# Flamingo gated block: both up-projections of the last pair of tiles ahead of the down-projections of the pair in front

## Chip, cores and metric

The kernel runs on one core of one Trainium2 chip, as one program. The metric is the device time of one execution in microseconds (us), lower is better. TensorE (PE) does the matmuls, VectorE (DVE) and ScalarE (ACT) read their results from PSUM, GpSimd (POOL) works on SBUF alone, and SyncE (SP) issues every DMA.

## What is computed

For 16 sequences of 112 tokens (1792 tokens, width 512) a gated cross-attention is followed by a gated feed-forward network whose weights are rounded to -1, 0, 1 and whose activations are rounded to 8 bits with a scale of their own for each token.

```
def act_quant(x):
    scale = 127.0 / jnp.clip(jnp.max(jnp.abs(x), axis=-1, keepdims=True), EPS)
    return jnp.clip(jnp.round(x * scale), -128.0, 127.0) / scale
def bitlinear(x, w):
    return jnp.einsum('bsd,hd->bsh', act_quant(x), weight_quant(w))
...
x = x + jnp.tanh(g_xattn[0]) * _L0_xattn_ref(_layernorm(x), ...)
h = jax.nn.silu(bitlinear(x, w1)) * bitlinear(x, w3)      # x: layernorm of the line above, h: 1408 wide
x = x + jnp.tanh(g_ffn[0]) * bitlinear(h, w2)
```

## The kernel before

The first half of the program (up to about 280 us) is the attention, in 8 groups of two sequences. The second half is the feed-forward network on 14 tiles of 128 tokens, in 7 pairs: tile (i, u) has the pair number i from 0 to 6 (PAIRS is 7) and the side u of 0 or 1, and nearly every buffer and semaphore has two sides. Each engine has its own program, written out by hand, and runs it in order; engines meet at semaphores alone.

A tile (i, u) goes through these steps:

- SP turns the quantised input by a DMA transpose (`turn_x`, into `xqT`).
- PE does the up-projection `up(i, u)`: 24 matmuls in three column pieces j of 512, 512 and 384, each piece into two banks (`UP[j]`, for w1 and for w3). There is one set of these banks for all tiles, so piece j of a tile waits until the tile in front has been read from it (`h_ok[j]`), and signals `ab_mm[j]`.
- ACT does three SiLUs (`silu`, L563). DVE multiplies by the other product (`hidden`, L800, which signals `h_ok[j]`), takes the largest magnitude in two parts (`h_max`, L807) and makes the scale (`h_scale`, L811 to L815, which signals `hmul_ok`).
- ACT rounds in two halves (`round_h`, L574), POOL writes them as `hq` (`quant_h`, L392), and SP turns each half into `hqT` (`turn_h`, L315, signals `hT_in`). `turn_h(i, u)` first waits until the down-projection of tile (i - 1, u) has read `hqT` (`w2_mm[u]`).
- PE does the down-projection `down(i, u)`, 11 matmuls into the bank `Y_BANK[u]`, after a wait for `y_ok[u]`, that is for the result of tile (i - 1, u), which lies in the same bank. DVE then makes the output (`result(i, u)`, L837, signals `y_ok[u]`), and SP stores it (`store_y`, L319). `y_scale` (L818) makes the factor that the next `result` of its side uses.

PE's order is up(i, 0), down(i - 1, 0), up(i, 1), down(i - 1, 1). DVE's `tile(i, u)` has the steps of gating first and `result(i - 1, u)` after them.

The last tile (6, 1) doesn't go by DMA: POOL quantises its first half and DVE its second (`quant_last`, L828 and L831), PE transposes them into the free banks 4 and 5 (`transpose_end`, L1069), and ACT and DVE copy them to `hqT` (`end_copy`, L569 and L823). PE starts down(6, 0) before these transposes and ends it between them:

```
down_part(0, range(0, 8))
transpose_end(0)
down_part(0, range(8, FC)).then_inc(w2_mm[0], 1)
transpose_end(1)
pe.wait_ge(y_ok[1], PAIRS - 1)
pe.wait_ge(end_a, 1)
down_part(1, HC[0])
```

Of the kernel before, what the change touches and what calls it, by code (L numbers as in the profile page):

```python
# [21 lines left out]
PAIRS = NT // 2  # L22
# [8 lines left out]
def flamingo_kernel(nc, x, ctxT, ctx, g_xattn, g_ffn, wqT, wkT, wvT, woT, wffn, out, o_dram):  # L31
# [14 lines left out]
    with keep:  # L46
# [6 lines left out]
        def sems(name, n=2):  # L53
            return [sem(f"{name}{i}") for i in range(n)]
# [110 lines left out]
        w2_mm, y_ok, y_out = sems("w2_mm"), sems("y_ok"), sems("y_out")  # L165
# [452 lines left out]
        def _(dve):  # L618
# [163 lines left out]
            def x_dequant(u):  # L782
                V.tensor_scalar(xdq[:, u, :], wdq[:, 0:2], c["xclip"](u), None, ALU.mult).then_inc(xdq_ok[u], 1)

            def x_scale(i, u):
                r = rstd2[:, bass.ds(2 * i + u, 1)]
                dve.wait_ge(xc_ok[u], i + 1)
                V.tensor_reduce(c["xamax"](u), xc[:, u, :], AX, ALU.max, apply_absolute_value=True).then_inc(xamax_ok[u], 1)  # L788
                dve.wait_ge(xamax_ok[u], i + 1)
                V.tensor_scalar(c["xclip"](u), c["xamax"](u), r, EPS, ALU.mult, ALU.max).then_inc(xinv_ok[u], 1)  # L790
                dve.wait_ge(xinv_ok[u], 2 * i + 1)
                V.reciprocal(c["xinv"](u), c["xclip"](u)).then_inc(xinv_ok[u], 1)
                dve.wait_ge(xinv_ok[u], 2 * i + 2)
                V.tensor_scalar(c["xmul"](u), c["xinv"](u), 127.0, r, ALU.mult, ALU.mult).then_inc(xmul_ok[u], 1)  # L794

            def hidden(i, u, j):
                a, n = HCH[j]
                dve.wait_ge(silu_ok[u], 3 * i + j + 1)
                dve.wait_ge(xdq_ok[u], i + 1)
                V.scalar_tensor_tensor(out=hid[:, u, a:a + n], in0=UP[j][1][:, 0:n], scalar=xdq[:, u, 1:2],  # L800
                                       in1=hid[:, u, a:a + n], op0=ALU.mult, op1=ALU.mult).then_inc(h_ok[j], 1)

            def h_max(i, u, part):
                for j in ((0, 1), (2,))[part]:
                    dve.wait_ge(h_ok[j], 2 * i + u + 1)
                a = slice(0, 1024) if part == 0 else slice(1024, F)
                V.tensor_reduce(hamax[:, u, part:part + 1], hid[:, u, a], AX, ALU.max, apply_absolute_value=True).then_inc(hamax_ok[u], 1)  # L807

            def h_scale(i, u):
                dve.wait_ge(hamax_ok[u], 2 * i + 2)  # L810
                V.tensor_scalar(c["hclip"](u), hamax[:, u, 0:1], hamax[:, u, 1:2], EPS, ALU.max, ALU.max).then_inc(hclip_ok[u], 1)  # L811
                dve.wait_ge(hclip_ok[u], i + 1)
                V.reciprocal(c["hinv"](u), c["hclip"](u)).then_inc(hinv_ok[u], 1)
                dve.wait_ge(hinv_ok[u], i + 1)
                V.tensor_scalar(c["hmul"](u), c["hinv"](u), 127.0, None, ALU.mult).then_inc(hmul_ok[u], 1)  # L815

            def y_scale(u):
                V.tensor_scalar(c["ydq"](u), c["hclip"](u), wdq[:, 2:3], None, ALU.mult).then_inc(ydq_ok[u], 1)  # L818

            def end_copy():  # L820
                dve.wait_ge(end_mm[1], 1)
                dve.wait_ge(w2_mm[1], PAIRS - 1)
                V.tensor_copy(hqT[:, 1, 6:FC, :], END_PS[1]).then_inc(end_b, 1)  # L823

            def quant_last(i, u):
                a = HALVES[1]
                dve.wait_ge(hmul_ok[u], i + 1)
                V.tensor_scalar(hid[:, u, a], hid[:, u, a], c["hmul"](u), MAGIC, ALU.mult, ALU.add).then_inc(last_r, 1)  # L828
                dve.wait_ge(last_r, 1)
                dve.wait_ge(hT_in[1][u], 16 * i)  # L830
                V.tensor_scalar(hq[:, u, a], hid[:, u, a], -MAGIC, None, ALU.add).then_inc(last_q, 1)  # L831

            def result(i, u):
                dve.wait_ge(w2_mm[u], i + 1)
                dve.wait_ge(ydq_ok[u], i + 1)
                dve.wait_ge(y_out[u], 16 * i)
                V.scalar_tensor_tensor(out=yb[:, u, :], in0=Y_BANK[u][:, :], scalar=c["ydq"](u),  # L837
                                       in1=x1[:, bass.ds(2 * i + u, 1), :].rearrange("p a d -> p (a d)"),
                                       op0=ALU.mult, op1=ALU.add).then_inc(y_ok[u], 1)

            def tile(i, u, first=False, after=True, more=True, last=False):
                hidden(i, u, 0)
                hidden(i, u, 1)
                h_max(i, u, 0)
                hidden(i, u, 2)
                h_max(i, u, 1)
                h_scale(i, u)
                if last:
                    quant_last(i, u)
                if after:  # L850
                    x_dequant(u)
                if more:
                    x_scale(i + 2, u)
                if not first:
                    result(i - 1, u)
                    dve.wait_ge(y_ok[u], i)
                if not last:
                    y_scale(u)
# [34 lines left out]
            moments(NT - 2, NT)  # L893
            deviations(4, NT, 2)
            tile(0, 0, first=True)
            tile(0, 1, first=True)
            tile(1, 0)
            tile(1, 1)
            with dve.Fori(2, PAIRS - 2) as i:
# [1 line left out]
                tile(i, 1)  # L901
            tile(PAIRS - 2, 0, more=False)
            tile(PAIRS - 2, 1, more=False)
            tile(PAIRS - 1, 0, after=False, more=False)
            tile(PAIRS - 1, 1, after=False, more=False, last=True)
            end_copy()
            result(PAIRS - 1, 0)
            y_scale(1)
# [4 lines left out]
        def _(pe):  # L913
            def products(dst, pairs):

                for n, (a, b) in enumerate(pairs):
                    ins = nc.tensor.matmul(dst, a, b, start=(n == 0), stop=(n == len(pairs) - 1))  # L917
                return ins
# [121 lines left out]
            def up(i, u, first=False):  # L1040
                pe.wait_ge(xqT_in[u], 16 * i + 16)
                for j, (a, n) in enumerate(HCH):
                    if first and j == 2:
                        for s in x1_ok:
                            pe.wait_ge(s, PAIRS)
                    if not first:
                        pe.wait_ge(h_ok[j], 2 * i + u)
                    products(UP[j][0][:, 0:n], [(xqT[:, u, c, :], WQ[:, c, a:a + n]) for c in range(DC)])
                    products(UP[j][1][:, 0:n], [(xqT[:, u, c, :], WQ[:, 4 + c, a:a + n])
                                                for c in range(DC)]).then_inc(ab_mm[j], 1)  # L1050

            def down_part(u, chunks):
                for c in chunks:
                    ins = nc.tensor.matmul(Y_BANK[u][:, :], hqT[:, u, c, :], w2q[:, c, :], start=(c == 0), stop=(c == FC - 1))  # L1054
                return ins

            def down(i, u, first=False):
                pe.wait_ge(hT_in[0][u], 16 * i + 16)
                if not first:
                    pe.wait_ge(y_ok[u], i)  # L1060
                down_part(u, HC[0])
                pe.wait_ge(hT_in[1][u], 16 * i + 16)
                down_part(u, HC[1]).then_inc(w2_mm[u], 1)
# [11 lines left out]
            down(0, 0, first=True)  # L1075
            up(1, 1)
            down(0, 1, first=True)
            with pe.Fori(2, PAIRS) as i:
                up(i, 0)
                down(i - 1, 0)  # L1080
                up(i, 1)
                down(i - 1, 1)
            pe.wait_ge(hT_in[0][0], 16 * PAIRS)
            pe.wait_ge(hT_in[1][0], 16 * PAIRS)
            pe.wait_ge(y_ok[0], PAIRS - 1)
# [41 lines left out]
```

## Time and profile before

| | |
|---|---|
| time, median of 3 runs | 405.23 us (403.99 to 406.71) |
| the profiled execution | 404.11 us, its span 402.3 us |
| granted clock, mean | 0.999 |
| busy share of the span | PE 95%, DVE 59%, ACT 48%, POOL 49% |
| feed-forward stage | about 292 us to the end |

The span goes from the first to the last instruction of the trace; the execution's own time is 1.81 us above it. All positions below are us from the start of the span. A busy PE is not PE at its peak, since matmuls overlap; the time from the start of one stretch of matmuls to the start of the next is read instead. SPq is SP's issue queue, not the transfer itself.

### The profile page before, as it was taken

To read this page: it belongs to the slowest core of one execution; us is meant where nothing else is said; L and a number is where in the kernel's file an instruction comes from. 1 tells how busy PE (TensorE), PEld (TensorE's weight loads), DVE (VectorE), ACT (ScalarE), POOL (GpSimd) and SP (SyncE) were. 2 spreads that over 40 slices of the span, in tenths; PEclk is the share of its full clock that TensorE was granted. 3 is DMA by queue.
4 is the path that set the end of the run, shared out by engine and by line. 5 is a ranking of instruction groups with operands and counts; after the bars stand their busy time and mean duration, and the time that the engine had idled before them with its cause. 6 is when DMAs were issued, how large, how long until landed. Compare 5 with 4: busy or idle time off the path is not lost.

```text
span 402.3 us, 6676 instructions
## 1 busy us (share of the span) xinstructions
PE 382.0 (95%) x2192; PEld 288.8 (72%) x2201; DVE 238.9 (59%) x480; ACT 193.8 (48%) x286; POOL 195.7 (49%) x134
## 2 busy tenths in 40 slices
PE   2997999999999999999999999999987999999985
PEld 2985988988988888978978978888743444444432
DVE  5568568267145235334343153677877989999684
ACT  4433243244243577687787333232147465563631
POOL 1679784955865855865856800002205344352310
PEclk9999999999999999999999999999999999999999
DMA  7858798695535656956943624555102455445352
GB/s 245 314 191 304 253 369 279 183 346 173 137 143 191 220 207 200 308 188 227 340 169 100 222 93 144 156 201 186 25 15 55 103 93 111 114 93 119 89 120 82
DMA packets 46359, 71.49 MB, mean 178 GB/s; under 512 B 28804, under 2 KB 29828, under 8 KB 45956
## 3 DMA queue, kind: packets, MB, share of 16 engines
q1 hardware_dynamic: 46340, 71.25, 55.6%
q8 instruction: 10, 0.16, 0.2%
q14 instruction: 9, 0.07, 0.0%
HBM read 57.38 MB, written 7.34 MB: 161 GB/s over the span
## 4 chain that ended last, share of the span: by engine, by line
PE 67%; DVE 16%; issue 9%; ACT 4%; DMA 2%; DVEq 1%; POOLq 0%; SPq 0%; ACTq 0%
PE bank L917 62%; DVE hid L800 5%; DVE hamax L807 2%; ACT hid L574 2%; PE bank L957 1%; PE bank L974 1%; DVE yb L837 1%; PE bank L924 1%; ACT hid L563 1%; DVE xamax L788 1%; DMA wraw<-wqT 1%; DVE xb L635 1%; DVE hclip L811 1%; PE bank L1054 1%; DMA ot<-o_dram 1%
## 5 line engine op out<-in xcount | busy, mean ns | idle before, releaser
L917 PE MATMUL bank<-ffn_ternary,xqT 128*128 128x512 bf16 (+1 forms) x329 | 68.3, 361 | 3.4 <-DVE hid L800 3.1
L917 PEld LDWEIGHTS bank<-ffn_ternary,xqT 128*128 128x128 bf16 x336 | 32.7, 98 | 38.5 <-issue 4.0
L369 POOL TENSOR_TENSOR v_lo<-vraw,v_hi 125x1536 fp32r<-125x1536 f32 x16 | 56.3, 3516 | 1.3
L392 POOL TENSOR_SCALAR hq<-hid 128x768 bf16<-128x768 f32 (+1 forms) x27 | 20.8, 782 | 66.7 <-ACT hid L574 66.7
L362 POOL TENSOR_TENSOR kT_lo<-kraw,kT_hi 128x1500 fp32r<-128x1500 f32 x16 | 50.2, 3139 | 1.3
L574 ACT ACTIVATE hid<-hid,magic,hmul 128x768 f32<-128x768 f32 (+1 forms) x27 | 24.9, 969 | 44.1 <-DVE hmul L815 44.1
L367 POOL TENSOR_SCALAR v_hi<-vraw 125x1536 fp32r<-125x1536 f32 x16 | 23.7, 1484 | 38.6 <-PE bank L917 29.2
L360 POOL TENSOR_SCALAR kT_hi<-kraw 128x1500 fp32r<-128x1500 f32 x16 | 25.3, 1579 | 31.8 <-PE bank L917 17.7
L917 PE MATMUL bank<-xT_hi,wq_hi 128*128 128x224 f32 x128 | 37.1, 290 | 1.2 <-DVE xT_lo L641 1.2
L1054 PE MATMUL bank<-ffn_ternary,hqT 128*128 128x512 bf16 x152 | 35.2, 379 | 2.0 <-issue 2.0
L381 POOL TENSOR_SCALAR xc<-xc,xmul 128x512 f32<-128x512 f32 x14 | 9.7, 696 | 55.4 <-DVE xmul L794 55.4
L647 DVE TENSOR_TENSOR qT_lo<-bank,qT_hi 128x448 fp32r<-128x448 f32 x16 | 10.0, 625 | 44.8 <-ACT qT_hi L428 44.7
L917 PE MATMUL bank<-xT_hi,wq_lo 128*128 128x224 f32 x128 | 36.4, 284 | 0.0
L917 PE MATMUL bank<-xT_lo,wq_hi 128*128 128x224 f32 x128 | 36.4, 284 | 0.0
L917 PE MATMUL bank<-xT_hi,wk_lo 128*128 128x224 f32 x128 | 35.2, 275 | 0.0
L917 PE MATMUL bank<-xT_hi,wk_hi 128*128 128x224 f32 x128 | 35.1, 274 | 0.0
L917 PE MATMUL bank<-xT_lo,wk_hi 128*128 128x224 f32 x128 | 34.9, 273 | 0.0
L800 DVE SCALAR_TENSOR_TENSOR hid<-bank,xdq,hid 128x512 f32<-128x512 f32 (+1 forms) x42 | 28.2, 700 | 9.1 <-ACT hid L563 8.5
L1054 PEld LDWEIGHTS bank<-ffn_ternary,hqT 128*128 128x128 bf16 x154 | 14.9, 98 | 18.6 <-issue 2.4
L917 PEld LDWEIGHTS bank<-xT_hi,wq_hi 128*128 128x128 f32 x128 | 25.9, 202 | 1.6 <-DVE xT_lo L641 1.2
L917 PEld LDWEIGHTS bank<-xT_lo,wq_hi 128*128 128x128 f32 x128 | 25.9, 203 | 0.3
L917 PE MATMUL bank<-v_hi,pT_hi 125*112 125x512 f32 x64 | 25.9, 405 | 0.3 <-DVE wmean L721 0.3
(125 smaller groups left out, 955.9 us busy)
## 6 DMA issues: line engine op xcount, KB each, us to landing
ffn_raw<-wffn SPq DMA_DIRECT2D x24, 704.0 KB, 5.8
vraw<-ctx SPq DMA_DIRECT2D x16, 768.0 KB, 5.1
kraw<-ctxT SPq DMA_DIRECT2D x16, 750.0 KB, 5.5
xb<-x SPq DMA_DIRECT2D x16, 224.0 KB, 5.2
o_dram<-ob SPq DMA_DIRECT2D x16, 224.0 KB, 5.4
ot<-o_dram SPq DMA_DIRECT2D x14, 256.0 KB, 2.8
x<-x SPq DMA_DIRECT2D x7, 512.0 KB, 3.8
out<-yb SPq DMA_DIRECT2D x14, 256.0 KB, 2.2
```

What stands on the lines that cost most here:

```text
L360: eng.tensor_scalar(kT[HI][:, u, :, 0:KC], kraw[:, :, :], 1.0, 0.0, ALU.mult, ALU.add).then_inc(k_hi[u], 1)
L362: eng.tensor_tensor(kT[LO][:, u, :, 0:KC], kraw[:, :, :], fr(kT[HI][:, u, :, 0:KC]), ALU.subtract).then_inc(k_split[u], 1)
L367: eng.tensor_scalar(vv[HI][0:CK, u, 0:3, :], vraw[0:CK, :, :], 1.0, 0.0, ALU.mult, ALU.add).then_inc(vc_hi[u], 1)
L369: eng.tensor_tensor(vv[LO][0:CK, u, 0:3, :], vraw[0:CK, :, :], fr(vv[HI][0:CK, u, 0:3, :]), ALU.subtract).then_inc(v_split[u], 1)
L381: eng.tensor_scalar(xc[:, u, :], xc[:, u, :], col["xmul"][:, u:u + 1], MAGIC, ALU.mult, ALU.add).then_inc(xr_ok[u], 1)
L392: eng.tensor_scalar(hq[:, u, a], hid[:, u, a], -MAGIC, 1.0, ALU.add, ALU.mult).then_inc(hq_ok[u], 1)
L574: nc.scalar.activation(hid[:, u, a], hid[:, u, a], ACT.Identity, bias=magic[:, 0:1], scale=col["hmul"][:, u:u + 1]).then_inc(hr_ok[u], 1)
L647: V.tensor_tensor(qT[LO][:, d, :], two(Q_BANK[j % 2]), fr(qT[HI][:, d, :]), ALU.subtract).then_inc(qk_lo[j % 2], 1)
L800: V.scalar_tensor_tensor(out=hid[:, u, a:a + n], in0=UP[j][1][:, 0:n], scalar=xdq[:, u, 1:2], in1=hid[:, u, a:a + n], op0=ALU.mult, op1=AL ...
L807: V.tensor_reduce(hamax[:, u, part:part + 1], hid[:, u, a], AX, ALU.max, apply_absolute_value=True).then_inc(hamax_ok[u], 1)
L917: ins = nc.tensor.matmul(dst, a, b, start=(n == 0), stop=(n == len(pairs) - 1))
L1054: ins = nc.tensor.matmul(Y_BANK[u][:, :], hqT[:, u, c, :], w2q[:, c, :], start=(c == 0), stop=(c == FC - 1))
```

## The change

PE's loop ends one pair earlier. For the last two pairs the order becomes up(6, 0), up(6, 1), down(5, 0), down(5, 1). On DVE, `result(5, 0)` and its `y_scale(0)` leave `tile(6, 0)`, and `result(5, 1)` leaves `tile(6, 1)`; both stand behind `quant_last(6, 1)`. The programs of ACT, POOL and SP are the same.

```
@@ vector
-                if last:
-                    quant_last(i, u)
@@
-            tile(PAIRS - 1, 0, after=False, more=False)
-            tile(PAIRS - 1, 1, after=False, more=False, last=True)
+            tile(PAIRS - 1, 0, after=False, more=False, first=True, last=True)
+            tile(PAIRS - 1, 1, after=False, more=False, first=True, last=True)
+            quant_last(PAIRS - 1, 1)
+            result(PAIRS - 2, 0)
+            dve.wait_ge(y_ok[0], PAIRS - 1)
+            y_scale(0)
+            result(PAIRS - 2, 1)
+            dve.wait_ge(y_ok[1], PAIRS - 1)
             end_copy()
             result(PAIRS - 1, 0)
@@ tensor
-            with pe.Fori(2, PAIRS) as i:
+            with pe.Fori(2, PAIRS - 1) as i:
                 up(i, 0)
                 down(i - 1, 0)
                 up(i, 1)
                 down(i - 1, 1)
+            up(PAIRS - 1, 0)
+            up(PAIRS - 1, 1)
+            down(PAIRS - 2, 0)
+            down(PAIRS - 2, 1)
             pe.wait_ge(hT_in[0][0], 16 * PAIRS)
             pe.wait_ge(hT_in[1][0], 16 * PAIRS)
             pe.wait_ge(y_ok[0], PAIRS - 1)
             down_part(0, range(0, 8))
```

## Rows read from the trace of the kernel before

**Rows 1.** Chain that ended last: start, duration, engine, tile, line.

```profile
386.75 0.91 ACT hid L574
...
395.00 0.49 PE bank L1069 x6
...
399.05 0.75 DVE yb L837
```

**Rows 2.** Timeline of PE: start, us, line, operation, count, idle time before, releaser.

```profile
380.58 2.54 PE L1054 MATMUL bank<-ffn_ternary,hqT 128*128 128x512 bf16 x11
382.96 4.92 PE L917 MATMUL bank<-ffn_ternary,xqT 128*128 128x512 bf16 x23
387.71 2.54 PE L1054 MATMUL bank<-ffn_ternary,hqT 128*128 128x512 bf16 x11
391.97 1.89 PE L1054 MATMUL bank<-ffn_ternary,hqT 128*128 128x512 bf16 x8 [1.73 <-issue]
...
395.33 0.81 PE L1054 MATMUL bank<-ffn_ternary,hqT 128*128 128x512 bf16 x3
395.98 0.44 PE L1069 MATMUL bank<-identb,hq 128*128 128x128 bf16 x5
```

**Rows 3.** Timeline of DVE, last pair of tiles.

```profile
381.30 0.75 DVE L800 SCALAR_TENSOR_TENSOR hid<-bank,xdq,hid 128x512 f32<-128x512 f32 x1 [1.44 <-ACT hid L563]
...
385.74 0.75 DVE L837 SCALAR_TENSOR_TENSOR yb<-bank,ydq,x 128x512 f32<-128x512 f32 x1
386.53 0.21 DVE L818 TENSOR_SCALAR ydq<-hclip,wdq 128x1 f32<-128x1 f32 x1
388.26 1.41 DVE L800 SCALAR_TENSOR_TENSOR hid<-bank,xdq,hid 128x512 f32<-128x512 f32 x2 [1.52 <-ACT hid L563]
...
393.37 0.49 DVE L831 TENSOR_SCALAR hq<-hid 128x640 bf16<-128x640 f32 x1
393.78 0.74 DVE L837 SCALAR_TENSOR_TENSOR yb<-bank,ydq,x 128x512 f32<-128x512 f32 x1
```

**Rows 4.** Timeline of ACT, last pair of tiles.

```profile
385.82 1.84 ACT L574 ACTIVATE hid<-hid,magic,hmul 128x768 f32<-128x768 f32 x2 [3.51 <-DVE hmul L815]
387.56 1.72 ACT L563 ACTIVATE hid<-bank,xdq 128x512 f32<-128x512 f32 x3
```

**Rows 5.** Timeline of POOL, last tile.

```profile
394.02 0.83 POOL L392 TENSOR_SCALAR hq<-hid 128x768 bf16<-128x768 f32 x1 [5.43 <-ACT hid L574]
```

**Rows 6.** Timelines of PE and DVE at the second and third up-projection.

```profile
296.70 1.41 DVE L800 SCALAR_TENSOR_TENSOR hid<-bank,xdq,hid 128x512 f32<-128x512 f32 x2 [1.84 <-ACT hid L563]
...
297.60 1.24 PE L917 MATMUL bank<-ffn_ternary,xqT 128*128 128x512 bf16 x5 [1.01 <-DVE hid L800]
...
304.56 4.91 PE L917 MATMUL bank<-ffn_ternary,xqT 128*128 128x512 bf16 x23 [2.05 <-DVE hid L800]
```

**Rows 7.** Timeline of SP's queue: issues of DMA transposes.

```profile
377.42 1.22 SPq L307 DMA_TRANSPOSE xqT<-xq  x1
...
387.97 2.54 SPq L315 DMA_TRANSPOSE hqT<-hq  x2
```

**Rows 8.** View of the tile hqT: its 26 transposes, from issue to landing.

```profile
DMA to landing us min/median/max: 2.5/2.7/3.5
```

**Rows 9.** The page's DMA issues: count, KB each, us to landing.

```profile
out<-yb SPq DMA_DIRECT2D x14, 256.0 KB, 2.2
```

**Rows 10.** Timeline of PE in the first 22 us.

```profile
10.25 0.41 PE L917 MATMUL bank<-xT_lo,wq_hi 128*128 128x224 f32 x1
...
15.80 0.41 PE L917 MATMUL bank<-xT_hi,wq_hi 128*128 128x224 f32 x1
...
17.07 0.27 PE L917 MATMUL bank<-xT_lo,wq_hi 128*128 128x224 f32 x1
17.18 0.28 PE L917 MATMUL bank<-xT_hi,wq_lo 128*128 128x224 f32 x1
```

**Rows 11.** View by stretches, the last one: busy us of each engine, granted clock, DMA.

```profile
401.00:402.30 1.30, 0.00 (x0) 0.00 (x0) 0.00 (x0) 0.00 (x0) 0.00 (x0) 0.81 0.28 106
```

## The prediction

> **What bounds the kernel now.** The change touches only the last 20 us or so, so I read the chain of waits there first and then each engine's timeline beside it. Over the whole span PE is the busy engine, but in the last pair of tiles the chain [rows 1] leaves it: it goes from ACT's rounding to the SiLUs, to DVE's gating, to the rounding of the last tile, and returns to PE only for the transposes at 395.00. The reader should see a loop between ACT and DVE. ACT's rounding of tile (6, 0) starts at 385.82 when DVE has its scale, and the three SiLUs of tile (6, 1) follow without a gap at 387.56 [rows 4]; DVE stood idle for 1.52 us until the first of them was there [rows 3]. PE was not awaited: up(6, 1) began at 382.96 and its first piece, 8 of 24 matmuls in some 4.92 us, was ready near 384.7, almost 3 us before ACT came to it [rows 2, 4]. Its last piece ended at 387.88 (382.96 + 4.92), and ACT's third SiLU, which takes the last third of the 1.72 us from 387.56, came to it about 0.8 us later [rows 2, 4].
>
> **What the change moves on PE.** The up-projections are no longer separated by down(5, 0). Up(6, 1) then waits for its banks: the first gating step of tile (6, 0) runs from 381.30 for 0.75 us, to 382.05 [rows 3]. At the second up-projection the same wait stands in the trace: a gating step that began at 296.70 and took 0.75 ended at 297.45, and PE's matmuls began at 297.60, 0.15 us later [rows 3, 6]. So up(6, 1) starts at 382.05 + 0.15 = 382.20, 0.76 us earlier than now, and PE stands idle for some 1.5 us before it, in place of doing down(5, 0). Its input landed long before: the transpose was issued at 377.42 [rows 7], and even with the 3.5 us of the slowest of the other transposes [rows 8] it is there at 380.9. The gain of 0.76 us is worth nothing, since ACT's rounding of tile (6, 0) is what the SiLUs of tile (6, 1) wait for; if ACT and DVE waited for PE there, it would be 0.76 us of gain. An up-projection takes 4.75 us from start to start (387.71 - 382.96) and a down-projection 2.38 (382.96 - 380.58) [rows 2]. Down(5, 0) thus starts at 386.95 and ends at 389.49 (it is busy for 2.54), down(5, 1) starts at 389.33 and ends at 391.87. PE's code beyond the loop is straight instead of looped; no row shows a stall of PE at such an exit, and I take nothing for it. A stall after up(5, 1) and down(4, 1) would delay up(6, 0), and the ACT row of the pair shows the cover: what is late by less than about 0.8 us, as above, ACT does not see.
>
> **What it moves on DVE.** Leaving tile (6, 0) are `result(5, 0)`, 0.75 us, and `y_scale(0)`, 0.21 [rows 3]. They lie in the 1.52 us of idle time or directly before it, in the time in which DVE waits for ACT, so that their removal gains nothing. The chain of tile (6, 1) up to `quant_last` therefore ends where it does now: the last of its two operations runs from 393.37 to 393.86, and the operation behind it starts at 393.78, by overlap [rows 3]. That operation is `result(5, 1)` now and will be `result(5, 0)`: 393.78 to 394.52.
>
> **The new wait, and its price.** Down(6, 0) waits for `result(5, 0)`, as before, since both use one bank. Now that result is out at 386.49 (385.74 + 0.75) [rows 3], and the first 8 matmuls of down(6, 0) fit at 391.97 into a gap in which PE has nothing else to do: they are over at 393.86, and PE then waits for POOL's half of the last tile, ready at 394.85 (394.02 + 0.83), to start transposing at 395.00 [rows 1, 2, 5]. After the change the result is out at 394.52, and the matmuls start 0.15 us later, at 394.67, the same signal delay as above; POOL to PE shows 0.15 as well. Eight of them hold PE for 8 x 0.217 = 1.73 us, by the step of the three that follow (395.98 - 395.33 = 0.65 for three) [rows 2]. Queued behind them are the six transposes of the last tile, which so begin at 394.67 + 1.73 = 396.40 in place of 395.00. That is **+1.40 us**, and from there on everything is in one row: ACT's copy waits for these transposes, down(6, 1) for the copies, the last result (399.05 now [rows 1]) for down(6, 1), and the last store for that. Nothing in this rest is removed, so the delay goes through.
>
> **What else shifts, hidden.** On SP, `turn_h(6, 0)` waits for the end of down(5, 0). That was over before 383.2, and the transposes were issued at 387.97, when POOL was done; now it ends at 389.49, and they go out at about 389.6. From the first issue to PE's start it took 4.00 us (391.97 - 387.97) [rows 2, 7]; by that they land at 393.6, 1.1 us ahead of 394.67. Hidden, unless landing takes longer (below). Behind them in SP's queue stand the stores of pair 5. They go out at about 394.6 and 395.7, when their results are there. A store takes 2.2 us [rows 9], so the first lands near 396.8; `result(6, 0)`, which must wait for it as it reuses the buffer, needs down(6, 0), and its last three matmuls, moved by 1.40, end near 397.5 (395.33 + 0.81 + 1.40). The other lands near 397.9, and `result(6, 1)` comes at 400.45. On DVE, `result(5, 0)`, `y_scale(0)` and `result(5, 1)` end near 395.7 (394.52 + some 0.2 + 0.75, and the waits between); its copy, now at 396.51 and then near 397.9, is behind the transposes. All this is covered.
>
> **The sum.** +1.40 - 0 = +1.40 us. The span of 402.3 becomes 403.7 and the profiled execution's 404.11 becomes 405.5. That execution stands near the lower end of the three runs; on their median of 405.23 it is **406.6**, 0.35% slower, which a measurement of this kernel, whose runs lie up to 0.4% from their median, hardly tells from none (about 1% is the bound).
>
> **Rival 1: the clock falls (slower by more than 1%).** PE now stands idle from 391.87 to 394.67, 2.8 us, against 1.73 before the 8 matmuls today [rows 2]. The trace shows 2.05 us of idle time followed by an up-projection of the usual length, 4.91 us [rows 6], so that gap cost nothing. Against that, at the very end the granted clock averages 0.81 in the last 1.30 us [rows 11], between the two levels, with PE without work since 399.0: there it fell. And near the program's start matmuls came at (15.80 - 10.25) / 26 = 0.213 us a step, and later ones of the same form at 0.11 [rows 10], a factor of 1.9 between the levels of 1.2 and 2.4 GHz. If the clock falls in the gap, the 22 matmuls from 394.67 on (8, 3 and 11, 0.217 each, 4.8 us) take 0.9 x 4.8 = 4.3 us more and the 11 transposes, which hold PE for about 0.7 us, 0.6 more: +1.4 + 4.9 = +6.3, or 411.5. It decides from where the clock falls within 2.8 us; that lies between 2.05, which did no harm, and the some 3 us of the end. The Trainium skill ("TensorE: Matmul & The Clock Gate", section "Why this matters for your kernels") also warns of idle gaps between bursts of matmuls, after which the engine goes back to half rate. By that rule, if this gap counts as one, the time would be the 411.5 just worked out; the rows leave it open. 7 in 100.
>
> **Rival 2: the transposes of tile (6, 0) land last.** The second of them goes out about 1.33 us after the first (2.54 for the two, and one holds the queue for 1.22 [rows 7]), near 390.9, and must take 3.77 us to be later than 394.67. The longest of 26 took 3.5 [rows 8]. Should it take 4.3, that is 0.5 us more: 407.1. 6 in 100.
>
> **Rival 3: not slower.** If the chain of the last tile were paced by PE and by DVE's queue after all, it would start 0.76 us earlier by PE and 0.96 (0.75 + 0.21) by the removed operations, together 1.72 us: more than the 1.40, so -0.3 us, 404.9. It is not slower from 1.40 us of gain on. Against it stands the idle time of DVE until ACT's SiLU, and ACT without a gap [rows 3, 4]. 4 in 100. **Rival 4: the order has no effect**, because something that I have not seen covers the 8 matmuls: 405.2. The transposes stand behind them in PE's own order, so I give it 3 in 100.
>
> **How the numbers follow.** The forecast has 80 in 100, and its own range is 405.0 to 408.2: the step of 1.40 lies between 0.6 (if PE's 0.76 counts) and 1.9 (with rival 2), and the median of a few runs may lie 1 us to either side. Rivals 2, 3 and 4 fall in it or at its edge, the clock outside, so the range is 404.9 to 408.3. Slower by over 1% needs 409.3: the clock alone, 7 in 100. Faster by over 1% needs 401.2, for which no case stands; 2 in 100 for what I overlook.
>
> **What will show it.** PE's timeline: up-projections at 375.8 (as now, 380.58 - 4.75) and 382.2 with a gap of 1.5 between, two down-projections back to back to 391.9, a gap of 2.8 that ends on a DVE result, 8 matmuls at 394.7, transposes at 396.4. On DVE no L837 between the two tiles' gating, and two of them behind L831; its gating of tile (6, 1) at 388.26 as now, which is the proof that nothing was gained in front. The last result at 400.45. If the gating of the last tile starts earlier, the first part is wrong; if the 8 matmuls wait for a transpose, the second; if their step is above 0.3 us, the clock fell.

## The result and the profile after

The changed kernel takes 408.72 us (median of 10 runs, 406.40 to 410.62) against 405.44 of the kernel before (10 runs): a ratio of 1.009, interval 1.0065 to 1.0114, or 3.3 us more (2.6 to 4.6). Forecast were 406.6 and at most 408.3. The profiled execution took 408.69 us with a span of 406.6.

Spans of two executions also differ by what happened long before the change: tile (6, 0) starts its gating at 382.61 here and at 381.30 before [rows 3], after some 375 us that the change doesn't touch. So I read the **tail**: from the start of that gating step to the end of the span. Before it is 402.3 - 381.30 = 21.00 us, after it is 406.6 - 382.61 = 23.99: **+2.99 us**. Spans are given to 0.1 us, so such a difference is good to about 0.1 us; read to the start of the last result instead (L837, 399.05 before [rows 1] and 403.34 after), it is +2.98, and none of the tails below moves by more than 0.08.

PE's timeline after, of the stretch that answers to [rows 2]:

```profile
378.81 9.67 PE L921 MATMUL bank<-ffn_ternary,xqT 128*128 128x512 bf16 x47
388.32 4.91 PE L1058 MATMUL bank<-ffn_ternary,hqT 128*128 128x512 bf16 x22
395.98 1.86 PE L1058 MATMUL bank<-ffn_ternary,hqT 128*128 128x512 bf16 x4 [2.75 <-DVE yb L837]
398.06 1.39 PE L1058 MATMUL bank<-ffn_ternary,hqT 128*128 128x512 bf16 x3 [0.22 <-issue]
399.29 0.50 PE L1073 MATMUL bank<-identb,hq 128*128 128x128 bf16 x6
...
400.77 2.53 PE L1058 MATMUL bank<-ffn_ternary,hqT 128*128 128x512 bf16 x11
```

Both up-projections (48 matmuls, one record missing), both down-projections, then a gap of 2.75 us that ends on DVE's result, as forecast. The 8 matmuls behind it (7 records) hold PE from 395.98 to 399.29, 3.31 us; at the step of the kernel before, 0.217, eight take 1.73 [rows 2]. DVE's timeline, beside [rows 3]:

```profile
382.61 1.41 DVE L800 SCALAR_TENSOR_TENSOR hid<-bank,xdq,hid 128x512 f32<-128x512 f32 x2 [1.45 <-ACT hid L563]
...
389.57 1.41 DVE L800 SCALAR_TENSOR_TENSOR hid<-bank,xdq,hid 128x512 f32<-128x512 f32 x2 [2.48 <-ACT hid L563]
...
395.08 0.74 DVE L837 SCALAR_TENSOR_TENSOR yb<-bank,ydq,x 128x512 f32<-128x512 f32 x1
```

The gating of tile (6, 1) comes 6.96 us behind that of tile (6, 0), exactly as before (388.26 - 381.30). The time taken off DVE in front of it only made its wait for ACT longer, 2.48 us in place of 1.52. Nothing was gained there. The view by stretches, beside [rows 11] (busy us of each engine, granted clock, DMA), says why the matmuls were slow:

```profile
395.00:395.50 0.50, 0.00 (x0) 0.00 (x0) 0.50 (x2) 0.11 (x1) 0.17 (x1) 1.00 0.00 0
395.50:396.00 0.50, 0.03 (x1) 0.06 (x2) 0.47 (x3) 0.00 (x0) 0.50 (x1) 0.81 0.00 0
396.00:398.00 2.00, 1.84 (x4) 0.69 (x6) 0.73 (x2) 0.00 (x0) 0.16 (x1) 0.50 0.54 205
...
399.00:399.50 0.50, 0.50 (x6) 0.28 (x5) 0.00 (x0) 0.00 (x0) 0.00 (x0) 0.77 0.00 0
399.50:400.00 0.50, 0.50 (x8) 0.32 (x5) 0.00 (x0) 0.18 (x1) 0.00 (x0) 1.00 0.00 0
```

The granted clock fell to 0.50, the level of 1.2 GHz, just before the gap ended, and was back at 1.00 with the transposes. So the tail reads 1.40 us of order, as forecast, and 3.31 - 1.73 = 1.58 us of clock, together 2.98 of the measured 2.99. The same trace holds a second fall, in the third up-projection, behind the gap that had done no harm in the profile of before [rows 6]:

```profile
305.85 6.60 PE L921 MATMUL bank<-ffn_ternary,xqT 128*128 128x512 bf16 x23 [2.05 <-DVE hid L800]
```

The same 24 matmuls after the same 2.05 us, 6.60 us here and 4.91 before; the clock was still at 1.00 in their first 1.15 us. Its cost is hidden: ACT and DVE pace that stage, the gating of one tile still comes 6.97 us behind that of the tile in front (382.61 - 375.64), and PE only loses lead. That is why PE came to up(6, 1) late enough here to find its banks free, with no gap in front of it.

### The profile page after: what moved, and what is told of

It reads as the page before. It is cut to its first block, busy times and chain, and to the rows that moved or that the text cites. A ratio compares the mean times of both kernels' runs of the same rounds, so it can differ in the third digit from the quotient of the medians.

```text
span 406.6 us, 6672 instructions
## 1 busy us (share of the span) xinstructions
PE 385.2 (95%) x2192; PEld 289.3 (71%) x2201; DVE 238.1 (59%) x480; ACT 194.7 (48%) x286; POOL 195.9 (48%) x134
## 4 chain that ended last, share of the span: by engine, by line
PE 62%; DVE 15%; issue 7%; DMA 6%; POOL 5%; ACT 3%; DVEq 1%; SPq 0%; POOLq 0%; ACTq 0%
PE bank L921 55%; DVE hid L800 4%; DMA kraw<-ctxT 3%; PE bank L1058 3%; POOL kT_lo L362 2%; DMA ffn_raw<-wffn 2%; DVE hamax L807 2%; DVE yb L837 1%; DMA wraw<-wqT 1%; PE bank L978 1%; PE bank L961 1%; PE bank L928 1%; DVE xamax L788 1%; ACT hid L574 1%; POOL kT_hi L360 1%
## 5 line engine op out<-in xcount | busy, mean ns | idle before, releaser
L921 PE MATMUL bank<-ffn_ternary,xqT 128*128 128x512 bf16 (+1 forms) x329 | 69.8, 367 | 3.5 <-DVE hid L800 3.1
L1058 PE MATMUL bank<-ffn_ternary,hqT 128*128 128x512 bf16 x152 | 36.7, 390 | 3.1 <-DVE yb L837 2.7
L563 ACT ACTIVATE hid<-bank,xdq 128x512 f32<-128x512 f32 (+1 forms) x42 | 25.2, 641 | 4.0 <-PE bank L921 4.0
```

The source lines that it names most:

```text
L563: nc.scalar.activation(hid[:, u, c:c + n], UP[j][0][:, 0:n], ACT.Silu, scale=xdq[:, u, 0:1]).then_inc(silu_ok[u], 1)
```

## Experiments

Theory A says that the loss is the order (8 matmuls wait for `result(5, 0)`) plus the clock behind the gap. Theory B says that it is the transposes of tile (6, 0), which now wait for down(5, 0). Each line gives the timed ratio to the kernel before, the tail of the profiled execution, and how many timed executions had a mean clock of at most 0.992. A fall like that of the tail, half rate for some 3.3 us, takes 1.6 / 406 = 0.004 off the mean, so that 0.996 stands for one fall and 0.992 for two. The mean doesn't say where in the program a fall came.

| kernel | median, before, us | ratio (interval) | tail, us | two falls |
|---|---|---|---|---|
| change | 408.72, 405.44 | 1.009 (1.0065 to 1.0114) | +2.99 | 7 of 10 |
| change again (e7) | 407.80, 405.33 | 1.0055 (1.0034 to 1.0075) | +2.92 | 4 of 8 |
| own bank for down(6, 0) (e1) | 405.48, 404.56 | 1.0028 (1.0008 to 1.0049) | +0.39 | 0 of 12 |
| DVE's half alone (e2) | 408.41, 404.56 | 1.0092 (1.0061 to 1.0123) | +2.84 | 5 of 6 |
| gap filled (e3) | 406.73, 404.56 | 1.0054 (1.0029 to 1.0079) | +1.43 | 0 of 12 |
| PE's half alone (e4) | 407.67, 404.56 | 1.0089 (1.0055 to 1.0122) | +2.22 | 0 of 7 |
| ACT's order, PE's old order (e5) | 403.84, 405.33 | 0.9962 (0.9944 to 0.9981) | +0.22 | 0 of 10 |
| ACT's order, PE's new order (e6) | 405.92, 405.33 | 1.0014 (0.9993 to 1.0034) | +0.38 | 0 of 12 |
| before, early gaps filled (e8) | 405.67, 405.20 | 0.9995 (0.9974 to 1.0017) | +0.03 | 0 of 12 |
| change, early gaps filled (e9) | 407.02, 405.20 | 1.0034 (1.0010 to 1.0057) | +1.42 | 0 of 12 |
| e5, early gaps filled (e10) | 404.28, 405.20 | 0.9968 (0.9946 to 0.9989) | -1.20 | 0 of 12 |

**e1, the wait for `result(5, 0)` taken away by another bank**

```
-            pe.wait_ge(y_ok[0], PAIRS - 1)
-            down_part(0, range(0, 8))
+            pe.wait_ge(h_ok[1], NT)
+            down_part(0, range(0, 8), banks[0])
...
-            result(PAIRS - 1, 0)
+            result(PAIRS - 1, 0, banks[0])
```

> The change, with one thing taken out of its tail: down(6, 0) writes to bank 0, which the gating of tile (6, 1) has read, in place of the bank that result(5, 0) has still to read, so that PE no longer waits for result(5, 0). Theory A (order and clock: the 8 matmuls wait for result(5, 0), which costs 1.40 us, and the gap in front of them lets the clock fall, 1.58 us): the matmuls start when the transposes of tile (6, 0) land, about 1.0 us sooner than with the change, the gap is below 2 us, the clock stays at 1.00, and the time is 0 to +0.5 us against the kernel before, ratio 1.000 to 1.002. Theory B (it is the transposes, moved behind down(5, 0), that PE waits for): the loss stays, +2.5 to +3.3 us, ratio 1.006 to 1.008.

```profile
384.61 4.91 PE L921 MATMUL bank<-ffn_ternary,xqT 128*128 128x512 bf16 x24 [1.47 <-DVE hid L800]
389.36 4.91 PE L1058 MATMUL bank<-ffn_ternary,hqT 128*128 128x512 bf16 x22
396.02 1.89 PE L1058 MATMUL bank<-ffn_ternary,hqT 128*128 128x512 bf16 x8 [1.75 <-issue]
397.74 0.50 PE L1073 MATMUL bank<-identb,hq 128*128 128x128 bf16 x6
```

PE's timeline, from a trace in which the gating of tile (6, 0) starts at 383.71: the gap is 1.75 us, the matmuls start 4.02 us after the first transpose was issued (at 392.00), the 4.00 that the prediction took, and they keep the pace of 1.72 us for eight. The tail is +0.39, which is all that the late transposes cost once the result is out of the way. A holds, B is a small remainder. The timed ratio lies above the expected band, but its interval reaches down into it.

**e2, DVE's half alone** (the results moved, PE's loop as before)

```
-            with pe.Fori(2, PAIRS - 1) as i:
+            with pe.Fori(2, PAIRS) as i:
...
-            up(PAIRS - 1, 0)
-            up(PAIRS - 1, 1)
-            down(PAIRS - 2, 0)
-            down(PAIRS - 2, 1)
```

> DVE's half of the change alone: results (5, 0) and (5, 1) stand behind the quantising of the last tile, PE keeps its order of before. Theory A: the whole loss, with a gap of PE of about 4.4 us in front of the 8 matmuls; +1.4 us by the order and 1.6 to 2.5 by the clock, ratio 1.007 to 1.010. Theory B (the loss is PE's order, which sends the transposes later): the transposes go out when they did before, and the time is within 0.5 us of before, ratio 0.999 to 1.001.

```profile
391.06 2.54 PE L1058 MATMUL bank<-ffn_ternary,hqT 128*128 128x512 bf16 x11
398.03 2.75 PE L1058 MATMUL bank<-ffn_ternary,hqT 128*128 128x512 bf16 x8 [4.44 <-DVE yb L837]
400.58 0.84 PE L1073 MATMUL bank<-identb,hq 128*128 128x128 bf16 x6
```

```profile
391.33 2.56 SPq L315 DMA_TRANSPOSE hqT<-hq  x2
```

A gap of 4.44 us, matmuls and transposes slow, +2.84: DVE's half gives the whole loss, with the transposes out in time (issued at 391.33, 0.27 us behind the start of down(5, 1), as before). B has fallen as the cause of the loss. The clock's part, 2.84 - 1.40 = 1.44 us, is less than the 1.6 to 2.5 expected.

**e3, the gap filled with matmuls that nobody reads**

```
             down(PAIRS - 2, 1)
+            pe.wait_ge(h_ok[1], NT)
+            for n in range(10):
+                nc.tensor.matmul(banks[0][:, :], xqT[:, 1, n % DC, :], WQ[:, n % DC, 0:512], start=True, stop=True)
```

> The change, with 10 matmuls more between down(5, 1) and the wait for result(5, 0), into bank 0, whose products nobody reads: they fill about 2.2 of the 2.75 us in which PE stands idle. Theory A: the clock stays at 1.00, the 8 matmuls take 1.73 us and not 3.3, and the time is +1.4 us against the kernel before, ratio 1.003 to 1.004. Rival (the 8 matmuls are slow for another reason than the idle gap, say the stores and transposes beside them): 3.3 us again, ratio 1.007 to 1.009.

```profile
392.87 2.32 PE L1093 MATMUL bank<-ffn_ternary,xqT 128*128 128x512 bf16 x10
395.84 1.89 PE L1058 MATMUL bank<-ffn_ternary,hqT 128*128 128x512 bf16 x8 [0.65 <-DVE yb L837]
397.56 0.50 PE L1073 MATMUL bank<-identb,hq 128*128 128x128 bf16 x6
```

The matmuls start on the same signal and take 1.72 us to the transposes: +1.43 in the tail, the order without the clock. The timed ratio is higher (+2.2 us, interval 1.2 to 3.2); it holds the 1.4 but doesn't show it by itself.

**e4, PE's half alone** (`result(5, 0)` stays between the gating of the two tiles)

```
-            tile(PAIRS - 1, 0, after=False, more=False, first=True, last=True)
+            tile(PAIRS - 1, 0, after=False, more=False)
...
-            result(PAIRS - 2, 0)
-            dve.wait_ge(y_ok[0], PAIRS - 1)
-            y_scale(0)
```

> PE's half of the change alone: both up-projections stand in front of down(5, 0) and down(5, 1), while DVE keeps result(5, 0) and its scale between the gating of the two last tiles (result(5, 1) comes behind the quantising, as before). Theory A: DVE then waits for down(5, 0), which ends about 3 us after DVE comes to it, and the gating of tile (6, 1) starts some 2.2 us later; PE has no gap over 2.1 us; +2.2 us, ratio 1.005 to 1.006, with the clock at 1.00. Theory B (the loss is in PE's order itself, through the late transposes, and DVE's order costs nothing): also some +3 us, but with PE waiting for a transpose in front of the 8 matmuls and DVE's gating not delayed.

DVE's and then PE's timeline:

```profile
390.80 0.75 DVE L837 SCALAR_TENSOR_TENSOR yb<-bank,ydq,x 128x512 f32<-128x512 f32 x1 [3.74 <-PE bank L1055]
391.72 1.40 DVE L800 SCALAR_TENSOR_TENSOR hid<-bank,xdq,hid 128x512 f32<-128x512 f32 x2
```

```profile
394.88 1.89 PE L1055 MATMUL bank<-ffn_ternary,hqT 128*128 128x512 bf16 x8 [1.75 <-issue]
398.44 0.49 PE L1070 MATMUL bank<-identb,hq 128*128 128x128 bf16 x6 [1.68 <-POOL hq L392]
```

DVE stands for 3.74 us until down(5, 0) is done and the last tile's gating starts 9.14 us behind the other's (391.72 - 382.58) in place of 6.96: +2.18, with +2.22 in the tail and no gap of PE above 1.75. As A expected. The timed ratio, 1.0089, is above the expected 1.005 to 1.006; its interval begins at 1.0055. The two halves lose by different mechanisms, so neither is worth keeping alone.

**e5 and e6, ACT's order changed** (e1's bank and DVE's order of the change in both; e5 has PE's old order, e6 the change's)

```
-            tile(PAIRS - 1, 0, more=False)
-            tile(PAIRS - 1, 1, more=False, halves=HALVES[0:1])
+            for j in range(3):
+                silu(PAIRS - 1, 0, j)
+            silu(PAIRS - 1, 1, 0)
+            round_h(PAIRS - 1, 0, HALVES[0:1])
+            silu(PAIRS - 1, 1, 1)
+            round_h(PAIRS - 1, 0, HALVES[1:2])
+            silu(PAIRS - 1, 1, 2)
+            round_h(PAIRS - 1, 1, HALVES[0:1])
```

> PE's order of before, DVE's order of the change, down(6, 0) in bank 0, and on ACT the three SiLUs of tile (6, 1) moved between the two roundings of tile (6, 0): SiLU 0, rounding of the first half, SiLU 1, second half, SiLU 2. Theory C (the step between the two last tiles is paced by ACT's order, rounding ahead of SiLU, so that neither PE's earlier up-projection nor DVE's removed result can gain anything): now the gating of tile (6, 1) can start right behind the scale of tile (6, 0), and the scale of tile (6, 1) comes 1.5 us earlier than now; the transposes of tile (6, 0) land when they did, and the end moves by -1.3 us, ratio 0.996 to 0.998. Rival (the step is paced by PE or by DVE's own queue, as rival 3 of the prediction has it): no gain from ACT's order, ratio 0.999 to 1.001.

> As the run with ACT's new order, but with PE's order of the change (both up-projections first). Theory C with the transposes as the next bound: the gating of tile (6, 1) is as early as there, but down(5, 0) ends 6 us later than in the old order, the transposes of tile (6, 0) land near the time at which the last tile is quantised, and the 8 matmuls keep PE until 0.4 us after the present start of its transposes: +0.3 to +0.5 us against the kernel before, ratio 1.000 to 1.002. Rival (the earlier up-projection is worth its 0.76 us once ACT lets it through): a gain of 1.5 us or more, ratio below 0.997.

e5 is faster than both kernels, 0.4% below the kernel before. Its profiled execution, though, is one of its slower ones and shows no gain in the tail (+0.22). DVE, ACT and the stretches of e5:

```profile
387.50 0.75 DVE L806 SCALAR_TENSOR_TENSOR hid<-bank,xdq,hid 128x512 f32<-128x512 f32 x1 [1.54 <-ACT hid L563]
```

```profile
386.78 0.69 ACT L563 ACTIVATE hid<-bank,xdq 128x512 f32<-128x512 f32 x1 [3.52 <-PE bank L927]
```

```profile
304.00:308.00 4.00, 3.18 (x10) 1.35 (x12) 3.79 (x7) 1.48 (x3) 1.49 (x3) 0.76 0.62 121
308.00:312.00 4.00, 4.00 (x18) 1.84 (x17) 2.92 (x10) 3.58 (x6) 2.21 (x3) 0.82 0.11 17
```

The clock fell in the third up-projection, PE lost its lead, and the SiLU that was put forward waited for up(6, 1). With ACT's old order such a loss costs nothing; with the new one it does. In e6 (PE's order of the change) the gating of the last tile starts 4.40 us behind the other's (386.92 - 382.52) in place of 6.96, but PE is back at the transposes:

```profile
388.17 4.91 PE L1064 MATMUL bank<-ffn_ternary,hqT 128*128 128x512 bf16 x22
394.83 1.89 PE L1064 MATMUL bank<-ffn_ternary,hqT 128*128 128x512 bf16 x7 [1.75 <-issue]
396.56 0.50 PE L1079 MATMUL bank<-identb,hq 128*128 128x128 bf16 x6
```

The last tile was quantised by 394.59 (POOL from 393.76 for 0.83), but the 8 matmuls started only at 394.83, 4.02 us after the transposes of tile (6, 0) were issued (390.81), and kept PE to 396.56: +0.38, as expected. The order of the change, which was to bring the last tile forward, is what takes the gain away.

**e7, the change again**

> The change itself again, beside the others on one chip. From its profile: +1.40 us by the order and +1.58 by the clock, so 3.0 us and a ratio of 1.007 to 1.009, with the clock at half rate in the 8 matmuls of down(6, 0) in every execution. Rival (the fall of the clock is an accident of some executions): a ratio of 1.004 to 1.006, and a clock of 1.00 in the tail of this profile.

The trace repeats the first one: a gap of 2.80 us, then 2.88 us from the first of the 8 matmuls to the transposes, a clock of 0.58 over 396 to 400, a tail of +2.92. The timed ratio, 1.0055, fell into the rival's band, so the expectation of 1.007 to 1.009 failed, and two falls came in 4 of the 8 executions and not in every one; the kernel before ran at a higher median in that sitting than in the one of e1 to e4 (405.33 against 404.56).

**e8 to e10, two early gaps of PE filled** (in the kernel before, in the change, in e5)

```
                     transpose_x(g + 1, 0)
+                    if first:
+                        pe.wait_ge(gates_ok, 1)
+                        for n in range(8):
+                            nc.tensor.matmul(AV_BANK[:, :], wsp[0][HI][:, n % DC, 0:P], wsp[0][HI][:, n % DC, :], start=True, stop=True)
                     transpose_x(g + 1, 1)
...
             up(0, 1)
+            for n in range(8):
+                nc.tensor.matmul(Y_BANK[0][:, :], WQ[:, n % DC, 0:P], WQ[:, n % DC, 0:512], start=True, stop=True)
             up(1, 0)
```

> The kernel before with two of PE's gaps filled by 8 matmuls each, whose products nobody reads: the gap of 1.9 us near 36 us (between the first transposes of the second group) and the one of 2.05 us near 302 us (ahead of the third up-projection). Theory D: most of the scatter of all these kernels is a fall of the clock behind one of these gaps, which comes in some executions and not in others. Then every execution has a mean clock of 0.999 or more, and the median is that of the kernel before's own executions of that clock, about 1 us below its overall median, ratio 0.996 to 0.999. Rival: the scatter comes from the transfers of the first half, the share of executions at 0.996 stays and so does the time, ratio 0.999 to 1.002.

> The change with the same two gaps filled. What falls of the clock is left is the one in its tail, so that the mean clock of each execution tells whether it came: 0.996 with it, 1.00 without. Theory A: 0.996 or less in nearly every execution, and 3.0 us above the run of the kernel before that has the same two gaps filled. Rival (the fall is an accident of some executions): a good part of them at 1.00, and these only 1.4 us above it.

> The kernel with ACT's new order and PE's old one, with the same two gaps filled. In the profiled execution of the kernel without these fillers the clock fell ahead of the third up-projection, PE lost 1.7 us of its lead, and the first SiLU of the last tile waited for it. Theory C and D together: the clock stays at 1.00, SiLU 0 follows without waiting for PE, and it is 1.3 us faster than the run of the kernel before with the fillers; against the kernel before some 2.3 us in all, ratio 0.993 to 0.996. Rival (nothing is gained beyond what that kernel gained): ratio 0.996 to 0.998.

Theory D has fallen. In e8 all 12 executions had a mean clock of 0.999 or more (5 of the 29 of the kernel before beside it), and yet the median stayed and the spans form two clusters, three at 401.3 to 402.0 and nine at 403.2 to 404.7. The scatter of all these kernels is something else in the first half; its cause stays open.

e9 settles what the fall in the tail is worth. PE's timeline and the stretch behind the gap:

```profile
396.84 1.89 PE L1062 MATMUL bank<-ffn_ternary,hqT 128*128 128x512 bf16 x8 [2.80 <-DVE yb L837]
398.56 0.50 PE L1077 MATMUL bank<-identb,hq 128*128 128x128 bf16 x6
```

```profile
397.00:398.00 1.00, 1.00 (x6) 0.47 (x5) 0.60 (x1) 0.00 (x0) 0.02 (x1) 1.00 0.44 166
```

The same gap of 2.80 us, and the clock did not fall: 1.72 us for the eight, +1.42 in the tail. 8 of its 12 executions were at 0.999 or more, so with the early fillers the fall came in at most 4 of 12. Without them it came in both traces, and 11 of 18 executions of the change had two falls. "In nearly every execution" was wrong: it comes in some. One early gap was not filled in that trace: its first fillers came behind the idle time near 36 us (2.03 us, the clock held) and not in it, so that a mean clock of 0.995 may also stand for a fall there. Against e8, beside which it ran, e9 is 1.35 us slower (407.02 - 405.67): near the 1.4 of the rival, not the 3.0 of theory A.

e10 keeps its gain where e5's profile lost it. ACT, then DVE:

```profile
384.92 0.69 ACT L563 ACTIVATE hid<-bank,xdq 128x512 f32<-128x512 f32 x1 [2.61 <-PE bank L927]
385.81 1.03 ACT L574 ACTIVATE hid<-hid,magic,hmul 128x768 f32<-128x768 f32 x1 [0.20 <-DVE hmul L821]
386.75 0.67 ACT L563 ACTIVATE hid<-bank,xdq 128x512 f32<-128x512 f32 x1
```

```profile
381.30 1.41 DVE L806 SCALAR_TENSOR_TENSOR hid<-bank,xdq,hid 128x512 f32<-128x512 f32 x2 [1.44 <-ACT hid L563]
...
385.70 0.75 DVE L806 SCALAR_TENSOR_TENSOR hid<-bank,xdq,hid 128x512 f32<-128x512 f32 x1
```

The SiLU is there before the scale, and DVE goes from one tile to the other without the 1.52 us of waiting [rows 3]: -1.20 in the tail. The expected 0.993 to 0.996 was missed, since the fillers themselves brought nothing: 0.9968, as e5's 0.9962. Against e8 it is 1.39 us faster (405.67 - 404.28), where 1.3 was expected.

## Why the prediction was wrong

- **What bounds the tail: right.** ACT's order, rounding ahead of SiLU, paces the step between the two last tiles. It stayed at 6.96 us with the change, and only e5, e6 and e10, which change that order, shorten it (4.40 us in e6 and e10). PE's 0.76 us and DVE's 0.96 were worth nothing, as said.
- **Up(6, 1) from the first gating step on: right.** In e1 that step starts at 383.71; 383.71 + 0.75 + 0.15 = 384.61, the start in the trace, with down(5, 0) 4.75 us later. The profile after shows no gap there because PE was late by the early fall of the clock.
- **The term of the sum, +1.40: right.** The result at 395.08 to 395.82 and PE at 395.98 are the forecast signal and delay; where the clock held, the tails are +1.43 (e3) and +1.42 (e9).
- **Rival 2, the transposes: rightly put behind.** They landed 4.0 us after the first issue, and alone cost 0.39 us (e1).
- **Rival 1, the clock: the step that failed.** The sum had nothing for the clock; in the profile after it cost 1.58 us, more than the order's 1.40. The fall got 7 in 100 and stood outside the range. "The trace shows 2.05 us of idle time followed by an up-projection of the usual length" took one execution for a rule; in the profile after the same gap is followed by 6.60 us. Nor do the runs show a bound between 2.05 and 3 us: a fall came behind 1.85 us of idle time (e4), and behind 2.80 it came once (e7) and once not (e9). In the change the clock fell in both traces, and a mean clock of at most 0.992 came in 11 of its 18 executions and in 5 of 6 of DVE's half alone, but in none of the 53 executions of e1 and e3 to e6, which have the early gaps too but none above 1.75 us in the tail, and in none of the 76 executions of the kernel before timed beside the experiments. The longer gap in the tail is what these lack.
- **Its price was wrong too, the other way.** I let the clock stay low to the end, +4.9 us; in the profile after it was back after the 8 matmuls, and the price was 1.58. With that the rival would have been 405.23 + 1.40 + 1.58 = 408.2, inside the range and at 0.7% slower. The first ten executions then came out 0.4 us above the range and the eight of e7 (407.80) inside it; that difference is within the scatter.
- **The chances and the range:** the chances add up to 102 in 100, and the terms given for the forecast's own range make 404.8 to 408.1. Neither decides anything here.

What the trace doesn't settle is the timed share of the clock: the two sittings of the change gave 3.3 us (2.6 to 4.6) and 2.5 us (1.4 to 3.0), both with 2.98 in their interval, while the scatter of the first half, some 2 us, lies over both. Single executions don't separate it either: in the two sittings together the 11 with two falls have a median of 408.48 us and the other 7 of 407.48, but in e9 the 4 with a fall (406.38 to 407.17) are no slower than the 8 without (405.11 to 407.93). The 1.58 us are read from the trace.

## What to carry to other kernels

Before an engine's work is put ahead of another's, ask whose signal ends the wait in between: here it was ACT's own order, so clearing PE and DVE gained nothing, and only the kernels with ACT's order changed gained (e5 and e10, which also have the spare bank and DVE's new order; ACT's order by itself was not run). A result that frees a PSUM bank is part of the next matmul's path; a spare bank (e1) takes it off. And a gap of about two microseconds or more on PE should be priced as a chance of half rate for the matmuls behind it, however often one trace shows the clock holding.

## What the runs showed of the hardware that was not expected

The clock falls behind the same gap in some executions and not in others: 2.05 us ahead of the third up-projection (held in the kernel before, fell in the change and in e5), 2.8 us in the tail (fell in the change twice, held in e9). Of the twelve traces ten have a gap of 1.85 to 2.15 us near 36 us, with a fall behind it in six; nine have the one of 2.05 us ahead of the third up-projection, with a fall in two; four have one of 2.75 to 4.44 us in the tail, with a fall in three. When it fell it was at 0.50, and the eight matmuls of the tail took 3.31, 2.88 or 2.55 us (the change, e7, e2) in place of 1.73. The fall need not come in the gap: in the change it came just before the matmuls of the tail began again, in e7 and e2 after some of them had run, and in e4 over 1 us after the shortest gap with a fall behind it (PE, then two stretches):

```profile
37.73 0.60 PE L925 MATMUL bank<-ident,xb 112*128 112x112 f32 x4 [1.85 <-DVE xb L635]
```

```profile
38.00:39.00 1.00, 1.00 (x7) 0.72 (x6) 0.97 (x5) 0.53 (x1) 1.00 (x1) 1.00 0.70 126
40.00:42.00 2.00, 2.00 (x6) 1.38 (x6) 1.62 (x2) 0.00 (x0) 2.00 (x1) 0.50 0.45 187
```

What decides whether a gap is followed by a fall stays open. The Trainium skill ("TensorE: Matmul & The Clock Gate", section "Why this matters for your kernels") warns of throughput drops after idle gaps between bursts of matmuls. The traces agree that a gap can bring one, but the section speaks of longer gaps than most of these; here falls came behind gaps from 1.85 us on.

The granted clock doesn't show every slow stretch. Near the start of the kernel before, where matmuls come at 0.213 us a step and later ones of that form at 0.11 [rows 10], the view by stretches has 1.00 (why they are slow, no run shows):

```profile
10.00:12.00 2.00, 2.00 (x10) 2.00 (x11) 1.23 (x1) 0.54 (x2) 0.00 (x0) 1.00 0.98 407
```
